# Reordering one block of a state-space layer: gate projections before the transposes, exps and scores moved

### Which function is being tuned?

```python
zxbcdt = hidden_states @ in_proj_w.T           # gate, x, B, C, dt
xBC = silu(conv4(xBC) + conv_b)                # 4 taps along time
xs = x * dt[..., None]
Y = einsum(Gm * L, xs) + states                # Gm = C B^T, L = exp(segment sums of A dt)
y = (Y + D * x) * silu(gate)
y = y.reshape(b, l, 8, 1024)
y = y * rsqrt(mean(y * y) + EPS) * norm_w      # over each of 8 groups
x = layernorm(x + y @ out_proj_w.T)
x = layernorm(x + ffn(x))                      # gated, int weights with scales
```

### Which lines change?

On TensorE, units 2 and 3 run back to back, and then both groups of four transposes; they stood in turns. On ScalarE, the cast of the next weights (split_hi) goes behind the block's last exps and the first tap, the cast of the output weights behind the second tap and the first tanh, and the second gate tanh behind the next block's exps; at a group's end, it goes ahead of the second yt_hi and the square. On VectorE, both products with dt (x_times_dt) run between the late scores at the start of a block, the first skip term runs ahead of both silus and the second behind them, and the first score of batch 2 moves one block earlier. In the burst, the next group's exps and scores of batches 0 and 1 move one row tile later, and a score of batch 2 is added behind row tile 3.

```diff
@@ -541,39 +541,36 @@
             def one(k, par, kk, g, ahead=2, last=False):
                 nxt = 1 - par
                 decay(k, 2, heads=(1,))
-                if ahead == 2:
-                    split_hi(k + 11, nxt)
                 decay(k, 3)
                 if ahead:
                     act.wait_ge(prm_done, k + 11)
                     x_tap0(k + 1, 0, nxt)
+                if last:
+                    y_hi(g, 0)
+                if ahead == 2:
+                    split_hi(k + 11, nxt)
                 act.wait_ge(wo_in[par], (k - par) * 8 + 16)
                 act.activation(wo_raw[:, par, 0:HID], wo_raw[:, par, 0:HID], ACT.Copy,
                                scale=wo_raw[:, par, HID:HID + 1]).then_inc(wo_scaled, 1)
-                act.wait_ge(wo_scaled, k + 1)
-                act.wait_ge(out_done, g * TT + 1)
-                act.copy(r(wo_hi[:, bass.ds(kk, 1), :]), wo_raw[:, par, 0:HID].unsqueeze(1)).then_inc(wo_hi_done, 1)
                 if ahead:
                     act.wait_ge(y_mul, k * 2 + 1)
                     x_tap0(k + 1, 1, nxt)
                     x_tanh(k + 1, 0, nxt)
-                if last:
-                    y_hi(g, 0)
+                act.wait_ge(wo_scaled, k + 1)
+                act.wait_ge(out_done, g * TT + 1)
+                act.copy(r(wo_hi[:, bass.ds(kk, 1), :]), wo_raw[:, par, 0:HID].unsqueeze(1)).then_inc(wo_hi_done, 1)
                 if ahead:
                     decay(k + 1, 0, heads=(0,))
                     x_tanh(k + 1, 1, nxt)
                     decay(k + 1, 0, heads=(1,))
                     gate_tanh(k + 1, 0, nxt)
+                    if not last:
+                        decay(k + 1, 1)
+                        decay(k + 1, 2, heads=(0,))
+                    gate_tanh(k + 1, 1, nxt)
                 if last:
                     y_hi(g, 1)
                     square(g, 0)
-                    if ahead:
-                        gate_tanh(k + 1, 1, nxt)
-                if ahead:
-                    if not last:
-                        decay(k + 1, 1)
-                        decay(k + 1, 2, heads=(0,))
-                        gate_tanh(k + 1, 1, nxt)
 
             def square(g, t):
                 act.wait_ge(red_done, g * TT + (t + 1))
@@ -588,9 +585,9 @@
                         y_hi(g, 2 * t + 2)
                         square(g, t + 1)
                         y_hi(g, 2 * t + 3)
-                    if not final and t == 0:
+                    if not final and t == 1:
                         decay(g * GB + GB, 1)
-                    if not final and t == 1:
+                    if not final and t == 2:
                         decay(g * GB + GB, 2, heads=(0,))
                     if final and t >= 2:
                         turned_hi(t - 2)
@@ -809,7 +806,6 @@
             x_tap(0, 1, 3, 0)
             x_silu(0, 0, 0)
             x_silu(0, 1, 0)
-            x_times_dt(0, 0, 0)
             gate(0, 0, 0)
             dve.wait_ge(tr_free, 4)
             gate(0, 1, 0)
@@ -837,38 +833,37 @@
 
             def one(k, par, g, ahead=True, last=False):
                 nxt = 1 - par
-                score(k, 2, 0)
+                score(k, 2, 1)
+                x_times_dt(k, 0, par)
+                score(k, 3, 0)
                 x_times_dt(k, 1, par)
-                score(k, 2, 1)
-                score(k, 3, 0)
                 score(k, 3, 1)
                 if ahead:
-                    for s in range(1, TAPS):
-                        x_tap(k + 1, 0, s, nxt)
-                    x_tap(k + 1, 1, 1, nxt)
-                    x_tap(k + 1, 1, 2, nxt)
-                    x_silu(k + 1, 0, nxt)
-                    x_tap(k + 1, 1, 3, nxt)
-                if last:
+                    for q in range(2):
+                        for s in range(1, TAPS):
+                            x_tap(k + 1, q, s, nxt)
+                if last and not ahead:
                     rest(g, 0)
                 dve.wait_ge(wo_in[par], (k - par) * 8 + 16)
                 y_skip(k, 0, par)
+                if last and ahead:
+                    rest(g, 0)
                 if ahead:
+                    x_silu(k + 1, 0, nxt)
                     x_silu(k + 1, 1, nxt)
                 y_skip(k, 1, par)
+                if ahead:
+                    if not last:
+                        score(k + 1, 0, 0)
+                    gate(k + 1, 0, nxt)
+                    if not last:
+                        score(k + 1, 0, 1)
+                        score(k + 1, 1, 0)
+                        score(k + 1, 1, 1)
+                        score(k + 1, 2, 0)
+                    gate(k + 1, 1, nxt)
                 if last:
-                    if ahead:
-                        x_times_dt(k + 1, 0, nxt)
-                        gate(k + 1, 0, nxt)
                     rest(g, 1)
-                else:
-                    score(k + 1, 0, 0)
-                    score(k + 1, 0, 1)
-                    x_times_dt(k + 1, 0, nxt)
-                    gate(k + 1, 0, nxt)
-                    score(k + 1, 1, 0)
-                    score(k + 1, 1, 1)
-                    gate(k + 1, 1, nxt)
 
             def burst(g, final=False):
                 def sum_squares(t):
@@ -878,8 +873,6 @@
                                       ALU.add).then_inc(red_done, 1)
 
                 sum_squares(0)
-                if not final:
-                    gate(g * GB + GB, 1, 0)
                 if final:
                     gu_lo(0, 0)
                     gu_lo(1, 1)
@@ -897,10 +890,15 @@
                                              ALU.mult, ALU.add).then_inc(out_free, 1)
                     if t + 1 < TT:
                         rest(g, 2 * t + 3)
-                    if not final and t < 2:
+                    if not final and t == 1:
                         dve.wait_ge(g_in, g * 16 + 32)
-                        score(g * GB + GB, t, 0)
-                        score(g * GB + GB, t, 1)
+                        score(g * GB + GB, 0, 0)
+                        score(g * GB + GB, 0, 1)
+                    if not final and t == 2:
+                        score(g * GB + GB, 1, 0)
+                        score(g * GB + GB, 1, 1)
+                    if not final and t == 3:
+                        score(g * GB + GB, 2, 0)
                     if final:
                         dve.wait_ge(out_free, (NG - 1) * TT + (t + 3))
                         moments(t)
@@ -939,6 +937,7 @@
             for b in range(2):
                 for h in range(2):
                     score(0, b, h)
+            score(0, 2, 0)
             with group_loop(dve) as g:
                 with dve.Fori(0, GB // 2 - 1) as pair:
                     for par in range(2):
```

### What did one profiled run look like?

How to read it: one execution, slowest core, us unless ns; L and a number is a source line. 1 busy time by engine, 2 the same in 40 slices (tenths; PEclk the granted TensorE clock), 3 DMA queues, 4 the chain that set the end, 5 groups by cost and what they waited for, 6 DMA issues and landing times.

```text
span 1688.6 us, 33239 instructions
## 1 busy us (share of the span) xinstructions
PE 1659.4 (98%) x8672; PEld 1309.9 (78%) x8672; DVE 1305.9 (77%) x2015; ACT 1008.9 (60%) x1990; POOL 530.0 (31%) x460
## 2 busy tenths in 40 slices
PE   8998999999999999999999999999999999899998
PEld 6886777777777777777777777777777777688876
DVE  6876888789878977888788778877887688863334
ACT  6556775577557755775577557755775577432221
POOL 2463442244224422442244224422442243210000
PEclk9999999999999999999999999999999999999999
DMA  4235553155325532553255225522552254022100
GB/s 163 94 119 157 130 132 86 47 133 131 81 48 135 129 79 53 134 130 76 56 131 133 72 59 129 135 69 60 131 134 66 58 130 120 1 75 73 33 19 37
DMA packets 176126, 159.57 MB, mean 94 GB/s; under 512 B 68960, under 2 KB 151136, under 8 KB 175968
## 3 DMA queue, kind: packets, MB, share of 16 engines
q1 hardware_dynamic: 176096, 159.22, 36.5%
HBM read 150.23 MB, written 8.91 MB: 94 GB/s over the span
## 4 chain that ended last, share of the span: by engine, by line
PE 85%; DVE 5%; issue 4%; ACT 4%; DMA 1%; DVEq 0%; POOL 0%; SPq 0%; ACTq 0%; POOLq 0%
PE ip L1049 48%; PE ip L1203 17%; PE yp L1153 9%; PE ip L1260 3%; PE tr L1137 3%; PE yp L1049 3%; DVE xc L724 1%; DVE m_sb L822 1%; PE df L1090 1%; ACT sq L580 1%; DVE yt_lo L835 1%; PE yp L1196 1%; ACT yt_hi L539 1%; ACT df L531 1%; ACT df L529 0%
## 5 line engine op out<-in xcount | busy, mean ns | idle before, releaser
L1049 PE MATMUL ip<-x_hi,w_hi 128*128 128x512 f32 x1264 | 519.6, 411 | 4.1 <-DVE xc L724 2.2
L1049 PE MATMUL ip<-x_hi,w_lo 128*128 128x512 f32 x1264 | 501.0, 396 | 0.0
L1049 PE MATMUL ip<-x_lo,w_hi 128*128 128x512 f32 x1264 | 500.6, 396 | 0.0
L724 DVE SCALAR_TENSOR_TENSOR xc<-ip,prm,xc 128x510 f32<-128x510 f32 (+2 forms) x432 | 317.9, 745 | 31.8 <-ACT xc L456 14.4
L529 ACT ACTIVATE df<-cum_i,neg_cum_j 128x256 f32<-128x256 f32 x512 | 240.7, 470 | 124.8 <-DVE m_sb L822 116.1
L822 DVE SCALAR_TENSOR_TENSOR m_sb<-df,g_sb 128x384 f32<-128x384 f32 x512 | 271.0, 552 | 35.4 <-ACT df L531 26.9
L1049 PEld LDWEIGHTS ip<-x_hi,w_hi 128*128 128x128 f32 x1264 | 238.6, 189 | 64.9 <-issue 10.5
L1049 PEld LDWEIGHTS ip<-x_hi,w_lo 128*128 128x128 f32 x1264 | 238.7, 189 | 58.0
L1049 PEld LDWEIGHTS ip<-x_lo,w_hi 128*128 128x128 f32 x1264 | 239.1, 189 | 49.1
L390 POOL TENSOR_TENSOR work<-work 128x512 f32 (+1 forms) x128 | 187.9, 1488 | 203.0 <-DVE work L829 203.0
L321 POOL TENSOR_TENSOR w_lo<-w_raw,w_hi 128x1024 fp32r<-128x1024 f32 x71 | 156.6, 2205 | 243.7 <-ACT w_hi L435 242.7
(11 more groups left out here) (115 smaller groups left out, 2075.5 us busy)
## 6 DMA issues: line engine op xcount, KB each, us to landing
w_raw<-in_pack SPq DMA_DIRECT2D x64, 514.5 KB, 3.6
wo_raw<-out_pack SPq DMA_DIRECT2D x64, 257.0 KB, 2.7
cum_i<-cum_scratch SPq DMA_DIRECT2D x128, 128.0 KB, 2.4
cum_i<-cum_scratch SPq DMA_DIRECT2D x128, 112.0 KB, 2.4
cum_i<-cum_scratch SPq DMA_DIRECT2D x128, 96.0 KB, 2.3
cum_i<-cum_scratch SPq DMA_DIRECT2D x128, 80.0 KB, 2.2
cum_i<-cum_scratch SPq DMA_DIRECT2D x128, 64.0 KB, 2.3
g_scratch<-work SPq DMA_DIRECT2D x8, 768.0 KB, 3.6
```

The source lines that it names most:

```text
L724: dve.scalar_tensor_tensor(o[:, :, s:], i[:, :, :L - s], prm[:, par, col + 3 - s:col + 4 - s], o[:, :, s:], ALU.mult, ALU.add).then_inc(co ...
L1049: last = pe.matmul(bank, r(w[:, par, at:at + P]), r(x[:, c, q * HALF:(q + 1) * HALF]), start=(n == 0), stop=(n == 3 * KC - 1))
```

### What were the times without the change?

| what | value |
| --- | --- |
| time, median of 3 runs | 1686.73 us (1686.31 to 1687.73) |
| the profiled execution's own time, its span | 1690.41 us, 1688.6 us |
| busy share of the span: PE, DVE, ACT, POOL | 98%, 77%, 60%, 31% |
| granted TensorE clock, mean | 0.996 |
| one block in the chain of waits (822.31 to 942.55 us, eight blocks) | 15.03 us |
| twelve projection matmuls in that chain | 2.80 us |
| PE held up by other engines, 140 to 1440 us, all waits | 12.7 us |

### What did the forecast say?

TensorE was taken to bound the kernel. Group ends (+5 us), a stall (0 to 2 more) and the last block's scan (half a microsecond gained) gave 1686.7 + 4.5, about 1691 us, 8 in 10 between 1681 and 1697.

### What happened to the run time?

Run time stayed within half a per cent, up by 0.23%.

The changed kernel takes 1691.51 us (1689.77 to 1692.56, 14 runs) against 1687.03 us for the kernel before on the same chips: 1.0023 times, 95% interval 1.0015 to 1.0032. By the medians it is 4.5 us slower; the interval stands for 2.5 to 5.4 us.

A forecast was written before the change was run, and what follows sets the result against it.

The forecast's parts named there:

- TensorE bounds the kernel, so only its own stream and its waits count: Wherever the change acts: spare time on VectorE, ScalarE or GpSimd is worth nothing; TensorE's held-up time is only 12.7 us.
- Eight transposes in a row save nothing: Inside each block: eight merged transposes take 0.88 us, twice the 0.44 of four, so merging saves about nothing.
- The early tanh costs 0.7 us at each of seven group ends: At group ends: reduce ends near 945.9, TensorE wants it at 945.20; 0.7 us lost seven times, 5 us.
- The 0.33 us stall of TensorE, inside the burst, moves a row tile on with the scores and may come twice: In the burst: the stall at 957.38 moves a row tile on with the exps; 0 to 2 us more.
- No gain outside the last block: Whole kernel: the only gain counted in the sum was about half a microsecond at the last block's scan.
- The half microsecond foreseen there: At the end of the last group: the last block's scan gains about half a microsecond.

### Why was the prediction right, and which step of it failed?

The main cause of the 4.5 us is at the ends of the groups. ScalarE executes in program order; with the second gate tanh ahead of the second yt_hi and the square, these two wait for the last projection. (yt_hi is the high part of the gated product; square and reduce make the sum of squares that TensorE needs ahead of a row tile's second chunk; the burst is the output product behind a group.) The first reduce of the burst ends at 945.64 us instead of 943.49, and TensorE, which is ready for it at 945.20, waits. From scan to scan a group's end takes 63.53 us instead of 62.70, 5.8 us over seven. Putting this tanh (and the gate that it feeds) back alone took the changed kernel from 1691.5 to 1684.7 us; moving it ahead alone in the kernel before cost 7.3 us.

- **TensorE bounds the kernel, so only its own stream and its waits count: right.** VectorE's busy time grew by 62 us (1305.9 to 1368.3), and blocks by 0.02 us. The prediction counted 14.3 us of VectorE's work in a block of 15.03; the traces show 13.4 before and 14.3 after.
- **Eight transposes in a row save nothing: right, by a hair on the wrong side.** They take 0.88 us, four take 0.44. With the tanh put back as well, blocks took 15.03 us with the transposes in turns and 15.05 with eight in a row.
- **The early tanh costs 0.7 us at each of seven group ends: right in mechanism, a little small.** The yt_hi was foreseen at 942.25 and came at 942.06; the reduce was foreseen to end near 945.9 and ended at 945.64. The wait is 0.56 us, and getting going again costs more: the two sum matmuls and the passage to the next ones take 0.38 us in the chain where they take 0.12 without a wait. 0.56 + 0.26 = 0.82 us, the 0.83 us seen from scan to scan, and 5.8 us over seven.
- **The 0.33 us stall of TensorE, inside the burst, moves a row tile on with the scores and may come twice: it moved, and came once.** By itself that is no change against before. But with the scores put back to their old row tiles and the early tanh kept, the stall was gone and the kernel took 1687.06 us: the time that TensorE loses at the reduce would have absorbed it. Per group end the wait for the reduce costs 0.82 us and the stall 0.44, and the kernel before paid the stall too.
- **No gain outside the last block: wrong, and this step failed.** The second scan starts at 166.71 us instead of 171.29, 4.6 us gained. In the kernel before, ScalarE waited 2.12 us for a weight transfer and cast for 1.04 us ahead of exps that TensorE needed, so that TensorE waited 3.27 us; behind that wait (and one of 1.58 us) its granted clock was 0.50, 1.2 instead of 2.4 GHz, from 156 to 162 us, where twelve projection matmuls took 5.3 us instead of 2.9. Moving that cast alone brought the second scan to 166.33 us, and the clock stayed at 1.00. The prediction read the steady blocks and the group's end, and left the opening out.
- **The sum came out for a reason that it didn't contain.** From the two traces: bursts +5.8 us, opening -4.6, blocks +2.1 (about 0.02 each, and more in the first and last groups). That is 3.3 us of the 4.5, and inside the measured interval of 2.5 to 5.4. What is left would have to lie at the end of the last group, and there the traces don't settle it. The last scan starts 3.9 us later in its block (13.36 us behind the scan before it instead of 9.42), and time comes back behind it. From the last scan but one to the end, four traces with the changed last block take 261.0 to 263.4 us and three with the old one 262.5 to 265.1; the clock of TensorE falls there in another place in each, as the last section shows. The half microsecond foreseen there is neither shown nor refuted. So that the sum came out at 1691 us is in part luck: the terms that it lacked, the opening, the blocks and the end, cancel in large part.

### What carries over to other kernels?

Where one engine bounds a kernel, read what feeds it at the seams between stages, not in the steady loop: an instruction that waits for a late producer holds up everything behind it in its engine's list, so it belongs behind work whose inputs are already there. Look at every seam, the opening too, and at each try to say who waits for whom; two moves that look independent can share one slack, and a stall on the path can hide or bring out the next one. A move that is harmless in one order can cost dearly in another: the cast whose move gains 4.6 us in the opening cost 35 us by itself, without the rest of the new order around it.

### What did the runs show of the hardware?

**VectorE and GpSimd slow each other.** silu, which reads two inputs from SBUF, got almost twice as long on average for the same work, as its groups show, before and after (engine, line, operation, shapes, count, busy us, mean ns, idle before):

```profile
L781 DVE SCALAR_TENSOR_TENSOR work<-work,xc 128x512 f32<-128x512 f32 x128 | 88.8, 694 | 3.7 <-ACT work L461 1.2
```

```profile
L778 DVE SCALAR_TENSOR_TENSOR work<-work,xc 128x512 f32<-128x512 f32 x128 | 152.7, 1234 | 1.2 <-ACT work L461 1.2
```

One block of the kernel after, VectorE and GpSimd (timelines):

```profile
906.76 0.68 DVE L778 SCALAR_TENSOR_TENSOR work<-work,xc 128x512 f32<-128x512 f32 x1
907.36 1.78 DVE L778 SCALAR_TENSOR_TENSOR work<-work,xc 128x512 f32<-128x512 f32 x1
...
907.02 1.57 POOL L390 TENSOR_TENSOR work<-work 128x512 f32 x1 [0.57 <-DVE work L825]
909.98 1.30 POOL L390 TENSOR_TENSOR work<-work 128x512 f32 x1 [1.39 <-DVE work L825]
```

One block of the kernel before:

```profile
893.12 0.74 DVE L829 SCALAR_TENSOR_TENSOR work<-work,wo_raw,yp 128x512 f32<-128x512 f32 x1
...
892.65 2.95 POOL L390 TENSOR_TENSOR work<-work 128x512 f32 x2 [2.97 <-DVE work L829]
```

The first skip term now stands ahead of both silus, so it releases GpSimd's gated product just as they start. The silu that began before the product kept its 0.68 us, and the product took 1.57 us where the block's other one took 1.30; the second silu, issued while the product ran, took 1.78 us and ended 0.55 us after it. A skip term beside the product, whose yp comes from PSUM, kept its 0.74 us. The Trainium skill, "SBUF — State Buffer", section "Who interferes with whom", says that a VectorE instruction with two inputs in SBUF contends with a GpSimd instruction that reads SBUF, and one with a single SBUF input does not; this trace agrees (1.78 us against 0.68 for silu, 0.74 for the skip term). The longer silus, 64 us in all, make up VectorE's extra 62 us, and none of it shows in the blocks, where TensorE still sets the pace.

**A short wait costs TensorE more than its length.** At the group's ends a wait of 0.56 us cost 0.82 us from scan to scan (63.53 against 62.71 without it), one of 0.33 us 0.44 (63.53 against 63.09).

**Long waits were followed by stretches at half the clock.** In the opening of the kernel before, TensorE waited 3.27 and 1.58 us, and its granted clock was 0.50 (1.2 instead of 2.4 GHz) from 156 to 162 us; with the cast of the weights moved, the first of these waits was 0.23 us, and the clock stayed at 1.00. The last burst shows it too. A row-tile chunk of 24 matmuls, 5.74 us elsewhere, took 8.42 us at the burst's start in the profiled run of before: TensorE had been idle for 2.21, 0.43, 1.07 and 3.27 us in the 12 us ahead of it, and the clock was 0.50 from 1446 to 1452 us. In the run of after the chunk took 7.25 us, with a granted clock of 0.57 from 1449.3 to 1453.3 us. With the late tanh in the changed kernel it took 5.71 us at 1.00, because there the fall came earlier: behind a wait of 3.82 us the clock was 0.66 over the last scan, which took 4.21 us instead of 2.82. So the same code loses time in different places, and one trace of the end says little about another. It is not the profiled run alone: all 23 executions of the kernel before that ran beside the first experiments had a mean clock of 0.995 or 0.996, all 14 of the changed kernel 0.998 or 0.999.
